# Two graph convolutions: edges of 2048 nodes packed into nine gathers, gathered rows split for fp32r products, and the second one's scaling on ScalarE

**Trace summary.** The page is one execution under the profiler, slowest core; times in us unless marked ns, Lnnn a source line. Parts: engine busy times, 40 slices in busy tenths (PEclk is TensorE's granted clock), DMA queues, the critical chain, the costliest instruction groups (busy, mean ns, idle before and its releaser), DMA issues. The chain is left out here.

```text
span 3970.2 us, 99458 instructions
## 1 busy us (share of the span) xinstructions
PE 3668.3 (92%) x24072; PEld 3205.2 (81%) x24172; DVE 3246.4 (82%) x10284; ACT 2760.8 (70%) x6087; POOL 2283.7 (58%) x2607
## 2 busy tenths in 40 slices
PE   2799999999999899999999999988989987888888
PEld 2699999999999788888888888877777776777776
DVE  6899999999999688888888888875666656778777
ACT  0688888888888699999999999985555553222222
POOL 4555555555554544444444444427777776777776
PEclk9999999999999999999999999999999999999999
DMA  1445555454554678787778887766777777999998
GB/s 31 133 161 166 165 163 166 161 168 161 166 164 147 198 248 251 247 250 248 251 247 250 248 250 248 249 200 202 220 217 221 219 218 228 295 289 293 287 285 263
DMA packets 392341, 851.06 MB, mean 214 GB/s; under 512 B 70815, under 2 KB 72228, under 8 KB 392258
## 3 DMA queue, kind: packets, MB, share of 16 engines
q1 hardware_dynamic: 310664, 667.95, 48.3%
q0 software_dynamic: 79360, 181.48, 19.7%
q10 hardware_dynamic: 2266, 1.06, 0.1%
HBM read 542.09 MB, written 308.51 MB: 214 GB/s over the span
## 5 line engine op out<-in xcount | busy, mean ns | idle before, releaser
L1488 POOL DMA_INDIRECT c_gat<-g_rows,c_ix x980 | 963.0, 983 | 368.6 <-issue 261.5
L1247 POOL DMA_INDIRECT b_gat<-h,b_ix x588 | 611.8, 1040 | 273.5 <-POOL b_ix L1244 150.6
L1510 DVE SCALAR_TENSOR_TENSOR c_v<-c_psZ,rsdeg,bg_sb 128x128 f32<-128x128 f32 x1568 | 441.3, 344 | 379.9 <-PE c_psZ L1573 365.7
L1013 POOL DMA_INDIRECT a_xg<-in_x_dram,a_ix x588 | 592.7, 1008 | 274.6 <-POOL a_ix L1010 150.9
L1537 ACT ACTIVATE c_sums<-c_psT 128x512 f32<-128x512 f32 x392 | 234.0, 597 | 644.3 <-PE c_psT L1565 640.6
L1565 PE MATMUL c_psT<-c_hot,c_gat 128*128 128x364 f32 (+5 forms) x2352 | 609.8, 394 | 0.0
L1565 PEld LDWEIGHTS c_psT<-c_hot,c_gat 128*128 128x128 f32 x2352 | 414.7, 190 | 131.3 <-issue 74.7
L47 PE MATMUL a_psB<-w_hi,a_at_lo 128*128 128x256 f32 x1568 | 514.9, 328 | 0.3 <-DVE a_at_lo L1074 0.3
L48 PE MATMUL a_psB<-w_lo,a_at_hi 128*128 128x256 f32 x1568 | 442.0, 282 | 0.0
L49 PE MATMUL a_psB<-w_hi,a_at_hi 128*128 128x256 f32 x1568 | 441.7, 282 | 0.0
L1573 PE MATMUL c_psZ<-wg,c_sums 128*128 128x128 f32 x3136 | 415.2, 276 | 0.0
(11 more groups left out here) (178 smaller groups left out, 9593.2 us busy)
## 6 DMA issues: line engine op xcount, KB each, us to landing
h<-a_hout SPq DMA_DIRECT2D x196, 512.0 KB, 3.1
b_own<-h SPq DMA_DIRECT2D x196, 512.0 KB
c_own<-g_rows SPq DMA_DIRECT2D x392, 256.0 KB
x<-b_xs SPq DMA_DIRECT2D x196, 256.0 KB, 2.0
g_rows<-b_hn SPq DMA_DIRECT2D x196, 256.0 KB, 3.6
g_rows<-c_res SPq DMA_DIRECT2D x196, 256.0 KB
c_xs<-x SPq DMA_DIRECT2D x196, 256.0 KB
a_xg<-in_x_dram SPq DMA_DIRECT2D x195, 256.0 KB, 3.4
```

What stands on the lines that cost most here:

```text
L1013: pool.indirect_dma_start(xg[:, r, T + w, :], None, x, bass.IndirectOffsetOnAxis(ap=ix[:, r, w:w + 1], axis=0)).then_inc(gath_loaded[r], 16)
L1247: pool.indirect_dma_start(gat[:, r, w, :], None, h1, bass.IndirectOffsetOnAxis(ap=ix[:, r, w:w + 1], axis=0)).then_inc(gath_loaded[r], 16)
L1488: pool.indirect_dma_start(gat[:, p // 2, k, :], None, g, bass.IndirectOffsetOnAxis(ap=ix[:, here, w:w + 1], axis=0)).then_inc(gath_loaded[ ...
L1510: ins = nc.vector.scalar_tensor_tensor(out=v[:, p, t, :], in0=psZ[p][:, t * D:(t + 1) * D], scalar=c["rsdeg"][:, ds(s * T + t, 1)], in1=bi ...
```

**Timings so far.**

| What | us |
|---|---|
| Median of 3 runs | 3973.41 |
| Profiled execution, its own time | 3972.0 |
| Profiled execution, span | 3970.2 |
| PE busy | 3668.3 (92% of the span) |
| VectorE busy | 3246.4 (82%) |
| ScalarE busy | 2760.8 (70%) |
| GpSimd busy | 2283.7 (58%) |
| First convolution, first to last finished window (L1543) | 2695.7 to 3308.6 |
| Second convolution, first to last finished window (L1519) | 3329.1 to 3967.2 |
| Gathers of both convolutions (L1488), 980 | 963.0 |
| One-hot products of both (L1565), 2352 matmul records in 392 windows | 609.8 |
| Preparation: last gather of its lists starts (L340) | 60.27 |
| Preparation: VectorE starts on those lists (L547) | 86.68 |

**Task.**

```python
h = relu(layernorm(x))
x = x + gin2(relu(gin1(h)))             # two layers: h + segment_sum(h[src], dst), two products each
h = relu(layernorm(x))
# G1: two graph convolutions, a self loop on every node
deg = segment_sum(ones, dst) + 1        # self loop
r = rsqrt(deg)
for W, b in ((W1, b1), (W2, b2)):
    xw = h @ W
    h = relu(segment_sum(xw[src] * r[src] * r[dst], dst) + b)   # src, dst with the self loops
x = x + h
```

**Patch.** Four windows (2048 nodes) now share nine gathers, three for the first window and two for each of the others, and the one-hot of a gather covers 62 to 180 slots in each of 4 groups. ScalarE rounds the gathered rows to fp32r (`gat_hi`), VectorE subtracts to get the rest (`gat_lo`), and TensorE multiplies both by an fp32r one-hot. GpSimd gathers four windows ahead and waits for the split of the window that used the buffer. In the second convolution ScalarE scales the product from PSUM to SBUF (`zs`), and VectorE adds the bias and the residual two steps later; the store and the loads of the residual move by a step. The preparation makes 18 gathers of lists in place of 10, on 49 partitions in place of 98, and its semaphores are cleared together with those of the count pass.

```diff
-Q0 = [0, 45, 100, 145, 199]
-QN = [91, 55, 91, 111, 57]
-QAT = [0, 91, 146, 237, 348]
-QC = 405
+CHUNKS = [3, 2, 2, 2]
+Q0 = [0, 44, 98, 156, 214, 272, 332, 392, 450]
+QN = [92, 120, 138, 150, 162, 172, 180, 120, 62]
+QAT = [sum(QN[0:k]) for k in range(9)]
...
-        self.PAD = self.ER * P - e + 6 * P
-        self.HB = self.S // 2
+        self.PAD = self.ER * P - e + 10 * P
+        assert self.S % 4 == 0
+        self.GB = self.S // 4
...
-        prepare(nc, sh, c, tables, src, dst, dict(w1a=w1a, w1b=w1b, w2a=w2a, w2b=w2b, wg1=wg1, wg2=wg2,
+        early = []
+        prepare(nc, sh, c, tables, src, dst, early, dict(w1a=w1a, w1b=w1b, w2a=w2a, w2b=w2b, wg1=wg1, wg2=wg2,
                                                   b1a=b1a, b2a=b2a, b1b_again=b1b, b1b=b1b, b2b=b2b, bg1=bg1, bg2=bg2))
-        count_pass(nc, sh, c, dst)
+        count_pass(nc, sh, c, dst, early)
+        nc.clear_and_free_semaphores(early)
+        nc.all_engine_barrier()
         general_pass(nc, sh, c, tables, "g1", x, tables["sum128"], D, normed=True)
...
-                pool.wait_ge(start_ready, 3)
+                pool.wait_ge(start_ready, 2)
                 for kind in (1, 0):
-                    for k in range(5):
+                    for k in range(9):
                         pool.indirect_dma_start(run_c[:, kind, k, :], None, lists[kind],
-                                                bass.IndirectOffsetOnAxis(ap=start_c[:, k:k + 1], axis=0)
+                                                bass.IndirectOffsetOnAxis(ap=start_c[0:GB, k:k + 1], axis=0)
                                                 ).then_inc(run_c_in, 16)
...
+    LAG = 2 if final else 1
...
-        gat = sb("gat", [P, 2, 5, D])
+        gat = sb("gat", [P, K, W, D])
+        gat_hi, gat_lo = sb("gat_hi", [P, K, W, D], F32R), sb("gat_lo", [P, K, W, D], F32R)
         ix = sb("ix", [P, K, W], I32)
-        hot = sb("hot", [P, 2, T, QC])
+        hot = sb("hot", [P, T, QC], F32R)
         sums = sb("sums", [P, 2, R])
+        zs = sb("zs", [P, 2, T, D]) if final else None
         v = sb("v", [P, 2, T, D])
...
             @block.gpsimd
             def _(pool):
                 def step(s, p):
-                    if live(s + 4):
-                        if live(s):
-                            hold(pool, t_done, s + 1, c["pool_passed"])
-                        hold(pool, ix_ready, s + 5, c["pool_passed"])
-                        for k in ((0, 1) if p % 2 == 0 else (2, 3, 4)):
-                            here, w = (p // 2 * 2 + k // W), k % W
-                            pool.indirect_dma_start(gat[:, p // 2, k, :], None, g,
-                                                    bass.IndirectOffsetOnAxis(ap=ix[:, here, w:w + 1], axis=0)
-                                                    ).then_inc(gath_loaded[here], 16)
-                run_pipeline(pool, sh, step, -4, S, K)
+                    r = (p + 2) % K
+                    if live(s + 6):
+                        if live(s + 2):
+                            hold(pool, gath_lo, s + 3, c["pool_passed"])
+                        hold(pool, ix_ready, s + 7, c["pool_passed"])
+                        for w in range(CHUNKS[r]):
+                            pool.indirect_dma_start(gat[:, r, w, :], None, g,
+                                                    bass.IndirectOffsetOnAxis(ap=ix[:, r, w:w + 1], axis=0)
+                                                    ).then_inc(gath_loaded[r], 16)
+                run_pipeline(pool, sh, step, -6, S - 1, K)
 
             @block.vector
             def _(dve):
                 def step(s, p):
-                    r, p = p, p % 2
+                    r, r2, p = p, (p + 2) % K, p % 2
                     if live(s + 2):
                         if live(s - 2):
-                            dve.wait_ge(t_done, s - p)
-                        for k in ((0, 1, 2) if p == 0 else (3, 4)):
-                            ins = nc.vector.tensor_scalar(hot[:, (r // 2 + 1) % 2, :, QAT[k]:QAT[k] + QN[k]],
-                                                          c["iota"][:, :, 0:QN[k]],
-                                                          c["key_c"][:, ds((s + 2) * W + k % W, 1)], None, ALU.is_equal)
+                            dve.wait_ge(t_done, s)
+                        for w in range(CHUNKS[r2]):
+                            k = sum(CHUNKS[0:r2]) + w
+                            ins = nc.vector.tensor_scalar(hot[:, :, QAT[k]:QAT[k] + QN[k]], c["iota"][:, :, 0:QN[k]],
+                                                          c["key_c"][:, ds((s + 2) * W + w, 1)], None, ALU.is_equal)
                         ins.then_inc(hot_ready, 1)
-                    if live(s):
+                        n = CHUNKS[r2]
+                        dve.wait_ge(gath_hi, s + 3)
+                        nc.vector.tensor_tensor(gat_lo[:, r2, 0:n, :], gat[:, r2, 0:n, :], f32(gat_hi[:, r2, 0:n, :]),
+                                                ALU.subtract).then_inc(gath_lo, 1)
+                    if live(s) and not final:
                         dve.wait_ge(z_done, s + 1)
-                        if not final and live(s - 2):
+                        if live(s - 2):
                             dve.wait_ge(res_ready, s - 1)
                         for t in range(T):
                             ins = nc.vector.scalar_tensor_tensor(out=v[:, p, t, :], in0=psZ[p][:, t * D:(t + 1) * D],
                                                                  scalar=c["rsdeg"][:, ds(s * T + t, 1)],
                                                                  in1=bias[:, :], op0=ALU.mult, op1=ALU.add)
                         ins.then_inc(v_ready, 1)
-                        if final:
-                            dve.wait_ge(v_ready, s + 1)
-                            dve.wait_ge(x_loaded[r], count_of(s, r, K))
-                            if live(s - 4):
-                                dve.wait_ge(stored[r], count_of(s - 4, r, K))
-                            nc.vector.scalar_tensor_tensor(out=flat(res[:, r, :, :]), in0=flat(v[:, p, :, :]), scalar=0.0,
-                                                           in1=flat(xs[:, r, :, :]), op0=ALU.max,
-                                                           op1=ALU.add).then_inc(res_ready, 1)
-                run_pipeline(dve, sh, step, -2, S, K)
+                    if final and live(s - 2):
+                        dve.wait_ge(zs_ready, s - 1)
+                        nc.vector.tensor_tensor(v[:, p, :, :], zs[:, p, :, :],
+                                                bias[:, :].unsqueeze(1).to_broadcast([P, T, D]), ALU.add).then_inc(v_ready, 1)
+                        dve.wait_ge(v_ready, s - 1)
+                        dve.wait_ge(x_loaded[r2], count_of(s - 2, r2, K))
+                        if live(s - 6):
+                            dve.wait_ge(stored[r2], count_of(s - 6, r2, K))
+                        nc.vector.scalar_tensor_tensor(out=flat(res[:, r2, :, :]), in0=flat(v[:, p, :, :]), scalar=0.0,
+                                                       in1=flat(xs[:, r2, :, :]), op0=ALU.max,
+                                                       op1=ALU.add).then_inc(res_ready, 1)
+                run_pipeline(dve, sh, step, -2, S + 1, K)
 
             @block.scalar
             def _(act):
                 def step(s, p):
-                    r1, r0, q = (p + 1) % K, (p - 1) % K, (p + 1) % 2
-                    if live(s + 5):
-                        if live(s + 1):
-                            act.wait_ge(gath_loaded[r1], count_of(s + 1, r1, K) * (W - r1 % 2))
-                        nc.scalar.activation(ix[:, r1, 0:W - r1 % 2], c["idx_c"][:, ds((s + 5) * W, W - r1 % 2)],
-                                             ACT.Copy).then_inc(ix_ready, 1)
+                    r2, r0, q = (p + 2) % K, (p - 1) % K, (p + 1) % 2
+                    if live(s + 2):
+                        n = CHUNKS[r2]
+                        act.wait_ge(gath_loaded[r2], count_of(s + 2, r2, K) * n)
+                        if live(s - 2):
+                            act.wait_ge(t_done, s)
+                        nc.scalar.activation(gat_hi[:, r2, 0:n, :], gat[:, r2, 0:n, :], ACT.Copy).then_inc(gath_hi, 1)
+                    if live(s + 6):
+                        n = CHUNKS[r2]
+                        nc.scalar.activation(ix[:, r2, 0:n], c["idx_c"][:, ds((s + 6) * W, n)], ACT.Copy).then_inc(ix_ready, 1)
                     if live(s + 1):
                         act.wait_ge(t_done, s + 2)
                         if live(s - 1):
                             act.wait_ge(z_done, s)
                         nc.scalar.activation(sums[:, q, :], psT[q][:, :], ACT.Copy).then_inc(sums_ready, 1)
+                    if live(s - 1) and final:
+                        act.wait_ge(z_done, s)
+                        if live(s - 3):
+                            act.wait_ge(res_ready, s - 2)
+                        for t in range(T):
```

(131 more changed lines are left out.)

9 lines of the change are left out of this document (4 added, 5 removed).

**Estimate beforehand.** GpSimd's gathers were taken to bound, with VectorE and DMA within 0.1 us: steps of 2.92 and 3.10 us, 196 x (0.22 + 0.19) = 80 us saved, about 3 us added in preparation; 3896 us, 3850 to 3955 in 8 of 10 cases.

**Outcome.** The edit saved 1.6% of the run time.

The kernel after takes 3905.38 us (median of 4, 3903.75 to 3910.27) against 3970.68 us before in the same comparison: ratio 0.9839, 95% interval 0.9827 to 0.9851. The profiled spans are 3901.7 and 3970.2 us, 68.5 us apart.

A forecast was written before the change was run, and what follows sets the result against it.

The forecast's parts named there:

- the price: Both convolutions: a gather keeps its old cost, so GpSimd's step is 2.83 us in the first and 2.96 us in the second.
- The room: Both convolutions: steps taken as 2.92 and 3.10 us, as GpSimd, VectorE and DMA will not overlap perfectly.
- The wider one-hots: VectorE, each step: one-hots grow from 810 to 1,196 columns, adding some 0.40 us.
- The subtraction for the split: VectorE, each step: 288 elements, at 693 ns for 512, add some 0.39 us.
- the addition of the bias: VectorE, second convolution: one 512-wide addition per step at about 0.69 us, replacing 1.13 us of scaling from PSUM.
- TensorE's one-hot products: TensorE, each step: split matmuls start 0.11 to 0.23 us apart, about 1.2 us, under the old ones' 1.56 us.
- TensorE's wait for gathered rows: Second convolution: TensorE's 0.43 us wait per step should go, as gathers run four windows ahead.
- The predicted saving: Both convolutions: 196 steps, each saving 0.22 us in the first and 0.19 us in the second, 80 us together.
- its eight further gathers: Preparation: the eight added gathers hide behind VectorE's counting; wider key work there costs about 3 us.
- The second convolution's DMA work: Second convolution: gathers' 0.73 us of DMA time falls by a tenth, 0.07 us, so 2.95 us per step stay.
- The way to a slower kernel: Both convolutions: VectorE idles 0.6 us a step, giving 3.3 and 3.5 us, about 4045 us; slower given 0.08.
- The second convolution's scaling on ScalarE: Second convolution: VectorE loses 1.13 us of scaling from PSUM, regains about 0.69 us as an addition, and needs 2.96 us.

**Why the prediction was right, and where it was wrong.**

The main cause: GpSimd's indirect gathers bound both convolutions before and after, and the change issues 2.25 of them per window of 512 nodes (a step of the pipeline) for 2.5. The kernel after fell from 3970.7 to 3905.4 us; with one idle tenth gather put into each group of four windows, all else kept, it took 4039.4 us. So nine gathers in place of ten bring 134 us, and the rest of the change gives 67 us back; that each gather became 0.06 us dearer accounts for 2.5 x (0.063 + 0.060) x 196 = 60 of them.

- The prediction read from the gathers before the change, which mostly idle for nothing but their own issue, that GpSimd bounds. That was right: after the change gathers and the gaps between them fill 481.8 of 480 us in the first convolution and 501.8 of 500 us in the second (instructions at the edges count whole). With a gather less per four windows the kernel took 3786.3 us.
- The term that failed is the price. The prediction kept the old one, gather and gap to the next, at 1.256 us in the first convolution (2.83 us per step) and 1.314 us in the second (2.96). Gathers cost 1.319 and 1.374 us, so 2.25 of them need 2.97 and 3.09 us, and the steps measured 2.967 and 3.077. With the one-hots built only once, the gather itself fell from 1.019 to 0.949 us in the first convolution and the kernel to 3864.6 us: there, VectorE's one-hots lengthen the gathers of another engine. In the traces a gather that starts while VectorE works from SBUF to SBUF ends 0.82 us after that instruction, or takes its own 0.944 us where that is longer; in the first convolution 52 of 413 were held so before the change and 120 of 362 after it. For the second convolution this rests on the traces alone.
- The prediction did leave room, 2.92 and 3.10 us per step, but for another reason: GpSimd, VectorE and DMA would stand within 0.1 us of each other and not overlap perfectly. For the first convolution its own figures did not say that, with GpSimd at 2.83 us, VectorE at 2.70 and DMA at 0.72 x 3.14 - 0.07 = 2.19. The room, 0.09 and 0.14 us, came near what the dearer gathers cost, 0.14 and 0.13 us, by luck. VectorE was overestimated: 2.70 and 2.96 us per step predicted, 397.4 / 161.8 = 2.46 and 425.2 / 161.8 = 2.63 measured (364 gathers are 161.8 steps). The wider one-hots added 0.16 us and not 0.40 (402.2 us in 392 windows after, 341.3 before), because a build has a large fixed part: 416 ns for 368 columns, 598 ns for 720, so 0.52 ns for each further column. The subtraction for the split cost 179.2 / 392 = 0.46 us for 0.39 predicted, the addition of the bias 686 ns for about 690.
- TensorE's one-hot products were put at 1.2 us a step, counted from start to start, under 1.56 us of busy time before. Counted from start to start both times they went from 1.39 to 1.27 us in the first convolution. The saving was 0.1 us and not 0.36, which does not show in the time, as TensorE does not bound.
- The prediction expected TensorE's wait for gathered rows in the second convolution, 0.43 us a step, to go, as gathers now run four windows ahead. That was wrong: ScalarE waits 127.2 us of 500 for gathered rows, and TensorE 61.2 us, 0.38 us a step, for the split made of them. More buffers cannot remove a wait for an engine that is full; the wait only moved to the first reader.
- The predicted saving was 80 us, 43 in the first convolution and 37 in the second. Measured are 34.4 and 38.1; the second then starts to finish windows 4.8 us later after the end of the first, and the profiled spans differ by 68.5 us. The preparation, expected 3 us longer, ended 0.8 us later (the next stage's first copy starts at 109.41 us for 108.62), so its eight further gathers are hidden as predicted: the last starts at 77.11 us, and VectorE takes up their lists at 85.59.
- The second convolution's DMA work, put at 2.95 us per step as busy share times period, was no floor: with eight gathers per four windows, so about 0.07 us less by the same reckoning, the DMA engines ran at 336 GB/s and a step took 400 / 146.5 = 2.73 us.
- The way to a slower kernel, VectorE idle for 0.6 us a step in new waits for ScalarE's half of the split, did not happen: VectorE waits for it 42.0 us in 480, 0.26 us a step, while GpSimd fills the stretch anyway.
- The second convolution's scaling on ScalarE, which the prediction counted only to keep VectorE below the bound, is needed for that: with it put back on VectorE the kernel took 3940.1 us, with VectorE 96% busy and GpSimd full as well.

**What to carry to other kernels.**

Where one engine's instructions and their gaps fill a stretch, count how many of them the change takes away, and price them at what they will cost beside the other engines' new work: here 0.25 gather per step was worth 134 us, and 0.06 us on each of the others cost about half of it. To tell whether a queue bounds, add one idle instruction of its kind: a tenth gather per four windows, into a tile that nobody reads, cost what the bound said it would, 134 us for 132 expected.

**What was not expected of the hardware.**

A gather of 128 rows takes GpSimd 944 ns with no work of VectorE from SBUF to SBUF beside it, 957 ns at most in two stretches of each of the six kernels. One that starts while such an instruction runs ends 0.82 us after it, where that is later than its own 944 ns, so it takes up to 1.3 us in the first convolution after the change; with the scaling put back on VectorE the gathers of the second convolution averaged 1144 ns. In nine of ten held gathers of the two stretches after the change these 0.82 us are between 0.81 and 0.825.

The one-hot builds go at 0.52 ns per further column, 182 ns for 352. The Trainium skill ("VectorE: DVE Perf Modes", section "Mode 2×_2P — use both read ports for one tensor") says that an instruction with one source, from SBUF to SBUF, can take two elements per cycle through both ports. The trace agrees: at the page's clock of 0.96 GHz, 352 columns would need 183 ns, an estimate from that page. No run here shows the ports themselves.
